# One broadcast product on GpSimd for four scaled ones, with the factor 1024 moved to the evictions of the transposes

## The diff under test

GpSimd's four multiplications, each of one head's 128x128 probabilities by a column of reciprocals and by the constant 1024, become one multiplication of the 128x512 probabilities by the reciprocals, broadcast along each head. The constant moves to the high part (ScalarE) and the low part (VectorE) that are taken of the transposed probabilities. `P_SCALE` is `2.0**10`, `HPG` is 4, `P` is 128.

```diff
@@ -592,7 +592,7 @@
                                      accum_out=ssk[:, :]).then_inc(ssk_ready, 1)
                 if has(U, NU):
                     act_e.wait_ge(pT_done, U + 1)
-                    act_e.copy(pT_h[:, :], pT_ps[:, :]).then_inc(pTh_ready, 1)
+                    act_e.activation(pT_h[:, :], pT_ps[:, :], ACT.Copy, scale=P_SCALE).then_inc(pTh_ready, 1)
                 if r == 2 and has(i + 1, NG):
                     act_e.wait_ge(xT_done, i + 2)
                     act_e.copy(xT_h[:, :, :, :].rearrange("p c b t -> p (c b t)"), q_ps[(r + AHEAD_Q) % 2][:, :]).then_inc(xTh_ready, 1)
@@ -881,7 +881,8 @@
                 def transposed_low():
 
                     dve.wait_ge(pTh_ready, U + 1)
-                    dve.tensor_tensor(pT_l[:, :], pT_ps[:, :], pT_h[:, :], ALU.subtract).then_inc(pT_split, 1)
+                    dve.scalar_tensor_tensor(pT_l[:, :], pT_ps[:, :], P_SCALE, pT_h[:, :], ALU.mult,
+                                             ALU.subtract).then_inc(pT_split, 1)
 
                 if has(U - 1, NU):
                     dve.wait_ge(oTh_ready, U)
@@ -1053,9 +1054,9 @@
 
                     k = r % 2
                     wait_apart(pool, rps_ready, U + AHEAD_S + 1)
-                    for h in range(HPG):
-                        ins = pool.tensor_scalar(prob[k][:, h, :], prob[k][:, h, :], rps[k][:, h:h + 1], P_SCALE, ALU.mult, ALU.mult)
-                    ins.then_inc(prob_ready, 1)
+                    pool.tensor_tensor(prob[k][:, :, :], prob[k][:, :, :],
+                                       rps[k][:, :].rearrange("p (h o) -> p h o", o=1).to_broadcast([P, HPG, P]),
+                                       ALU.mult).then_inc(prob_ready, 1)
 
             slots(pool, slot)
```

## The program it belongs to

```python
q = (hidden_states @ Wq + bq).reshape(b, s, NH, HD).transpose(0, 2, 1, 3)
k = (encoder_hidden_states @ Wk + bk).reshape(b, se, NKV, HD).transpose(0, 2, 1, 3)
v = (encoder_hidden_states @ Wv + bv).reshape(b, se, NKV, HD).transpose(0, 2, 1, 3)
...
q = _rmsnorm(q, qn_w)
k = _rmsnorm(k, kn_w)
scores = jnp.einsum('bhsd,bhed->bhse', q, k) * scale
scores = scores + attention_mask[:, None, :, :]
probs = jax.nn.softmax(scores.astype(jnp.float32), axis=-1).astype(q.dtype)
out = jnp.einsum('bhse,bhed->bhsd', probs, v)
out = out.transpose(0, 2, 1, 3).reshape(b, s, NH * HD)
return out @ Wo
...
x = x + xattn(layernorm(x), ctx)
x = x + moe(layernorm(x))
```

## Where the time went without the edit

| what | value |
|---|---|
| median of three runs | 615.52 us (613.24 to 616.95) |
| the profiled execution's own time | 616.16 us, span 614.3 us |
| busy, whole span | PE 488.2, VectorE 434.2, ScalarE 382.2, GpSimd 396.3 us |
| busy from 200 to 250 us (50 us) | PE 47.06, VectorE 41.85, ScalarE 39.62, GpSimd 39.62 us; granted clock 1.00 |
| the four products of L1057, 256 in all | 101.2 us busy, mean 395 ns |
| GpSimd waiting at L1057 for the reciprocals of L951 | 63.1 us, 28 times |
| the scaled eviction L641 (ScalarE, 128x512) | 0.57 us |

### One profiled run, no edit

The page is one execution under the profiler, slowest core; times in us unless marked ns, Lnnn a source line. Parts: engine busy times, 40 slices in busy tenths (PEclk is TensorE's granted clock), DMA queues, the critical chain, the costliest instruction groups (busy, mean ns, idle before and its releaser), DMA issues.

```text
span 614.3 us, 13423 instructions
## 1 busy us (share of the span) xinstructions
PE 488.2 (79%) x4203; PEld 412.6 (67%) x4203; DVE 434.2 (71%) x1451; ACT 382.2 (62%) x1348; POOL 396.3 (65%) x577
## 2 busy tenths in 40 slices
PE   3889999999999998999899899999764105889600
PEld 2677898988888987888788788888542104666400
DVE  4668989989878887987898798779674301444336
ACT  3578898889877887787778788788741101333100
POOL 1246554556887788688778858877885671877530
PEclk9789999999998999999999999999988556999955
DMA  6800999100600150051010001001600002788989
GB/s 179 295 17 7 306 333 345 34 2 34 227 9 2 58 169 0 0 178 50 0 59 17 7 0 42 8 1 42 207 5 25 10 7 78 117 137 141 215 221 359
DMA packets 57584, 60.58 MB, mean 99 GB/s; under 512 B 7954, under 2 KB 52921, under 8 KB 57540
## 3 DMA queue, kind: packets, MB, share of 16 engines
q1 hardware_dynamic: 46788, 53.69, 27.7%
q0 software_dynamic: 10752, 6.35, 7.2%
HBM read 37.94 MB, written 38.88 MB: 125 GB/s over the span
## 4 chain that ended last, share of the span: by engine, by line
POOL 30%; issue 19%; PE 15%; DVE 13%; DMA 12%; ACT 7%; SPq 2%; POOLq 1%; DVEq 0%
POOL expert_rows L1018 14%; POOL prob L1057 8%; PE bank L371 8%; DMA token_sums<-q_parts 8%; POOL norm L1030 5%; ACT prob L635 4%; PE bank L477 3%; DVE prob L913 2%; PE bank L515 2%; DMA q_parts<-expert_rows 2%; POOL v_l L1037 2%; DVE nb L922 1%; DMA arena<-L_xattn_Wq 1%; DVE pT_l L884 1%; DVE oT_l L889 1%
## 5 line engine op out<-in xcount | busy, mean ns | idle before, releaser
L1057 POOL TENSOR_SCALAR prob<-prob,rps 128x128 f32<-128x128 f32 x256 | 101.2, 395 | 80.2 <-DVE rps L951 63.1
L1018 POOL DMA_INDIRECT expert_rows<-sendbuf,slot_idx x112 | 113.8, 1016 | 34.8 <-issue 28.9
L635 ACT ACTIVATE prob<-prob,nb 128x128 f32<-128x128 f32 x256 | 99.2, 390 | 18.1 <-DVE nb L922 17.8
L371 PE MATMUL bank<-xT_h,arena 128*128 128x256 f16 x512 | 100.2, 283 | 3.1 <-DVE xT_l L748 3.1
L1030 POOL TENSOR_TENSOR norm<-norm_arg,mhalf 128x5 f32<-128x5 f32 x65 | 77.2, 1187 | 29.9 <-DVE norm_arg L898 25.0
L477 PE MATMUL bank<-wo_h,oT_h 128*128 128x256 f16 x256 | 70.5, 275 | 9.7 <-DVE oT_l L889 9.5
L515 PEld LDWEIGHTS bank<-ones,q_sq 128*128 128x128 f32 x512 | 68.2, 195 | 11.5 <-ACT q_sq L619 3.0
L371 PE MATMUL bank<-xT_l,arena 128*128 128x256 f16 x256 | 72.6, 283 | 0.0
L913 DVE SCALAR_TENSOR_TENSOR prob<-bank,norm,mask_sb 128x128 f32<-128x128 f32 x256 | 71.6, 341 | 1.1 <-PE bank L371 1.0
L1074 POOL DMA_INDIRECT token_sums<-q_parts x32 | 49.5, 1547 | 35.1 <-DVE q_parts L975 17.3
L477 PE MATMUL bank<-wo_l,oT_h 128*128 128x256 f16 x256 | 70.4, 275 | 0.0
(11 more groups left out here) (146 smaller groups left out, 1296.2 us busy)
## 6 DMA issues: line engine op xcount, KB each, us to landing
arena<-token_sums SPq DMA_DIRECT2D x16, 512.0 KB, 6.7
token_sums<-zeros SPq DMA_DIRECT2D x3, 2048.0 KB, 8.1
expert_rows<-empty_row SPq DMA_DIRECT2D x1, 4624.0 KB, 20.3
q_parts<-expert_rows SPq DMA_DIRECT2D x32, 144.5 KB, 2.6
arena<-L_ffn_w_gate_up SPq DMA_DIRECT2D x2, 1792.0 KB, 15.8
arena<-L_ffn_w_gate_up SPq DMA_DIRECT2D x2, 1280.0 KB, 19.5
xg<-x SPq DMA_DIRECT2D x8, 256.0 KB, 3.8
cg<-ctx SPq DMA_DIRECT2D x8, 256.0 KB, 2.9
```

Source lines behind the costliest of these rows:

```text
L371: mm = pe.matmul(out_ap, lhsT=w, rhs=m, start=(n == 0), stop=(n == len(terms) - 1))
L635: ins = act_e.activation(p_h, p_h, ACT.Exp, bias=nb[r % 2][:, h:h + 1], accum_out=psm[r % 2][:, h:h + 1])
L1018: pool.indirect_dma_start(out=table, out_offset=bass.IndirectOffsetOnAxis(ap=idx[:, bb, k:k + 1], axis=0), in_=rows[:, bb, :], in_offset=N ...
L1057: ins = pool.tensor_scalar(prob[k][:, h, :], prob[k][:, h, :], rps[k][:, h:h + 1], P_SCALE, ALU.mult, ALU.mult)
```

## On the chip

The edit saved 2.4% of the run time.

The changed kernel takes 600.41 us (597.98 to 603.0) against 616.24 us (613.24 to 617.2) before, a ratio of 0.976 with a 95% interval of 0.9725 to 0.980. By the ratio that is 15 us less.

What follows compares the result with a forecast made beforehand. GpSimd and VectorE were taken to limit the loop in turn. 33 units on the chain at 0.4 us each gave 13 us, counted as about 9 us after losses to other engines: 606.5 us, range 598 to 616 us.

Steps and rivals of the forecast that it cites:

- GpSimd bounds the loop, with VectorE and TensorE close behind: Between about 150 and 440 us GpSimd and VectorE limit the batch-group loop in turn; products hold 8%, about 49 us.
- The product will take 1.3 us in place of 1.71 us, 0.4 us less: On GpSimd, one product of 512 elements replaces four of 128, saving 0.4 us per unit of work.
- 324 ns for each 128 elements: Size-dependent part of GpSimd's new product, beyond a fixed part near 100 ns, giving 1.40 us for 512 elements.
- The factor costs nothing where it goes: Factor 1024 in VectorE's subtraction (0.68 us scaled or plain) and ScalarE's copy (0.57 us scaled or plain) adds no time.
- 33 of the 64 units count: Of 64 units of GpSimd's products, 33 lie on the chain; at 0.4 us each they give 13 us.
- Of 13 us some 4 us are given back to VectorE, the exponentials and TensorE: In the loop, these take part of what GpSimd gives up, and GpSimd waits during VectorE's routing; about 9 us remain.
- The way to the other side: a float32 product at half the rate, 2.7 us: GpSimd's broadcast product runs near 2.7 us, making the kernel 33 us slower, about 648 us; chance of slower 0.10.

## Review

### Why the time fell, and what the prediction had right and wrong

**The main cause: the factor 1024 left GpSimd's instruction, and GpSimd is what most slots with scatters (the 36 of 64 slots in which it also issues scatter DMAs) wait for.** With nothing changed but the constant, 2.0 in place of 1024 in the same four products (and 1/2 in place of 1/1024 where it is divided out), the kernel took 603.24 us (ratio 0.979, 0.971 to 0.987), and four products with 2.0 beside scaled evictions took 604.34 us (0.982, 0.978 to 0.986); the whole change took 600.41 us (0.976, 0.9725 to 0.980). With the evictions' new forms alone it took 617.54 us against 617.4 us. In the slots with scatters the four products held GpSimd for 1.80 us with 1024 and for 1.39 us with 2.0, and the difference lies mostly in gaps of about 0.07 us behind each of them. That number alone accounts for 11 to 13 of the 15 us, by the ratios.

**The merge is worth 10 to 12 us in one place and costs 8 us in another.** With the single product in the 36 slots with scatters and four products (factor 1.0) elsewhere, the kernel took 592.51 us (0.963, 0.959 to 0.967). That is 10 to 12 us (by the ratios) below the kernels with four products and a factor of 2.0, since GpSimd is held for 1.00 us instead of 1.39 us. With the single product everywhere it is 8 us slower than that. In the slots without scatters the long product meets VectorE's routing steps: an operation on 16 elements took 898 ns instead of 173 ns on the mean, and one on 2 elements took 561 ns instead of 176 ns, and all that met a product ended within 0.03 us of its end. The distances between products grew most, by 4.0 of 6.7 us, in the slots with the operation on 2 elements; that these holds cause the whole 8 us is argued from this and not shown by a run. With four products (factor 1.0) in the slots with scatters, the single product in the others cost less, 3 to 5 us (607.35 us, 0.987, against the kernels with 2.0). All of the merge together is then 2 to 4 us on top of the number's departure, which the intervals of the runs don't separate from nothing. In a slot with scatters the merge saves GpSimd as much (0.39 us) as the number does (0.41 us); what it loses in the other slots makes the number the main cause.

The Trainium skill, on the page "SBUF — State Buffer", section "SBUF: two separate sides", says that VectorE and GpSimd share one pair of ports to SBUF, the memory on the chip that holds the probabilities, which a VectorE instruction takes when it runs in a mode with two ports, or has two inputs in SBUF while GpSimd reads there; whichever engine's instruction starts first has the pair until it is done, and the other one is blocked entirely. The trace agrees for the operation on 16 elements, which has two inputs in SBUF and ended 0.03 us after the product, and for a subtraction of 128x512 with one input in PSUM, which kept its 0.68 us beside the product. The operation on 2 elements has one input, and no run here shows whether it used both ports, nor that the ports are what held either of them.

Point by point:

- *GpSimd bounds the loop, with VectorE and TensorE close behind.* Right, and shown: a filler of 0.7 us put behind the product, after TensorE had been told that the probabilities were ready, took the kernel back to 614.64 us (0.9985, 0.9955 to 1.0015). The earlier arrival of the probabilities is worth nothing by itself that the runs could tell. Where GpSimd has no scatters its time is not paid for: the first two groups took 100.1 us before and 100.4 us after.
- *The product will take 1.3 us in place of 1.71 us, 0.4 us less.* This is the term that was mis-sized. The product took 1.06 us in slots with scatters. I took 324 ns for each 128 elements; cutting the product in four showed 0.14 us for each instruction and 1.67 ns for each element, 214 ns for 128. I also took the four products at 1.71 us, without the gap before the first and behind the last: with them GpSimd's work became shorter by about 0.9 us in such a slot, of which 0.43 us is in the products' own records and the rest in gaps.
- *The factor costs nothing where it goes.* Right: the evictions in their new forms changed the time by nothing (617.54 us against 617.4 us). What the step missed is that the number's departure pays. The sum put the whole saving down to four instructions becoming one, where the larger part of the 15 us has nothing to do with their number.
- *33 of the 64 units count.* Too many: 36 slots have scatters, six in each of the last six groups of eight, but the distance from one product to the next shrank by about as much as GpSimd's work (by 0.7 to 1.0 us) in only 25 of them, 22 us together.
- *Of 13 us some 4 us are given back to VectorE, the exponentials and TensorE.* The kind of loss was right, its size wasn't. 0.9 us in 36 slots is 32 us, and the kernel got 15 us. Some 10 us of it were never won, in the 11 slots whose distance to the next product hardly shrank or grew; in five of them GpSimd now waits 1.2 to 1.4 us for ScalarE's high part of v. Another 4 us went in the one slot of each of these groups in which the product holds VectorE's operation on 2 elements, a hold of GpSimd over VectorE that the prediction didn't name. The distances between products add up to 17 us less than before; the other 2 us were lost ahead of the first product and behind the last, where the traces of all runs differ by a few us.
- *The way to the other side: a float32 product at half the rate, 2.7 us.* It did not happen. The product of 128x512 with two float32 inputs took 1.06 us, the least of all forms that were tried. Only cut in four was it a little slower than four products by a column of scalars and 2.0 (1.43 against 1.39 us).

The predicted 606.5 us is 6 us above the measured time. That it came so close is in part luck: the saving (13 us forecast, some 32 us of GpSimd's work) and the part given back (4 us forecast, some 17 us) were both far too small, and lay against each other, and the prediction put the saving down to the merge, where leaving out 1024 alone gave 11 to 13 us.

What stays open: why 1024 costs what 2.0 and 1.0 do not. Only these three numbers were tried, so neither the rule nor the mechanism is known, nor whether it goes by the number in the instruction or by the size of the products that come out.

### What to carry to other kernels

Take an instruction's price from start to start of its successor on a busy stretch, not from its record: the gaps of 0.07 to 0.08 us behind each product weighed as much as the durations. Where two things change together (a constant and a merge), run each alone, even the one that looks free: here the constant was most of the gain. Before a GpSimd instruction is made longer, look at which VectorE operations run beside it: merging only in the slots with scatters gave 592.5 us, where merging everywhere gave 600.4 us.

### What the runs showed of the hardware that was not expected

- GpSimd's product of 128x128 float32 by a column of scalars and a constant holds the engine for 0.45 us with the constant 1024 (1.80 us for four) and for 0.35 us with 2.0 or 1.0 (1.39 us for four).
- The same product with one multiplication only takes 0.58 us (2.32 us for four), more than with two, and made the kernel 3.1% slower (634.1 us).
- A broadcast two-input product costs 0.14 us plus 1.67 ns per element, by four of 128 (1.43 us) and one of 512 (1.00 us). The Trainium skill, "GPSIMD Engine Reference", section "Elementwise — side-by-side cycle accounting", gives about 2.6 cycles per element for a two-input operation and 4,497 ns for an addition of 2,048 float32 elements, which is an estimate of about 1.1 us for 512 elements by proportion. The measured 1.06 us is close to it.
- VectorE's operations of 2 and of 16 elements took up to 0.81 and 1.04 us, in place of 0.17 us, when they met GpSimd's product of 128x512, and ended 0.02 to 0.03 us after it, all 12 times. With that product cut in four the one on 16 elements took at most 0.40 us.
